# Second biases of a dense mixture of experts: from one matmul per expert and token tile to one matmul per token tile

## What was changed

The fifth matmul of each token tile and expert is gone. The sum over experts of weight times bias is the product of the weights `we` (tokens x 8) and all eight biases (8 x 128), so once in each stage TensorE turns `we` in eight transposes, ScalarE copies the result from PSUM to `weT`, TensorE multiplies each token tile of it by the biases into PSUM banks 6 and 7, and VectorE adds the two banks to `z`. The biases come in one load at the head of the queue in place of eight small ones.

```diff
--- before.py
+++ after.py
@@ -1322,7 +1322,8 @@
             w1 = sb(st, tag + "_moe_w1", [P, 2, DFF])
             w2 = sb(st, tag + "_moe_w2", [P, 2, DFF])
             b1 = sb(st, tag + "_moe_b1", [P, 2, FC])
-            b2 = sb(st, tag + "_moe_b2", [1, 2, D])
+            b2 = sb(st, tag + "_moe_b2", [E, D])
+            weT = sb(st, tag + "_weT", [E, 2, 512])
             gw = sb(st, tag + "_gate_w", [P, E])
             gb = sb(st, tag + "_gate_b", [1, E])
             iota = sb(st, tag + "_iota", [P, E])
@@ -1415,8 +1416,8 @@
                         sp.dma_start(b1[:, r, :], b1_d[e]).then_inc(up_weights[r], 16)
                         wait(sp, down_made, 2 * (e - 1))
                         sp.dma_start(w2[:, r, :], w2_d[e]).then_inc(down_weights[r], 16)
-                        sp.dma_start(b2[:, r, :], b2_d[e]).then_inc(down_weights[r], 16)
-
+
+                    sp.dma_start(b2[:, :], b2_d.rearrange("e o d -> (e o) d")).then_inc(loaded2, 16)
                     each(sp, load, between=lambda: [sp.dma_start(to, frm).then_inc(loaded, 16) for to, frm in loads])
                     wait(sp, loaded, 16 * len(loads))
 
@@ -1433,7 +1434,7 @@
                                           start=True, stop=True).then_inc(up_made, 1)
 
                     def down(e, r, i):
-                        pe.wait_ge(down_weights[r], 32 * i + 32)
+                        pe.wait_ge(down_weights[r], 16 * i + 16)
                         for t in range(TILES):
                             k = t // 4
                             if t % 4 == 0:
@@ -1442,15 +1443,30 @@
                                 wait(pe, down_read, 2 * (e - 2) + k + 1)
                             o = psum[:, 2 + 2 * r + k, (t % 4) * D:(t % 4 + 1) * D]
                             for c in range(FC):
-                                pe.matmul(o, hT[:, r, c, t * P:(t + 1) * P], w2[:, r, c * D:(c + 1) * D], start=(c == 0), stop=False)
-                            mm = pe.matmul(o, ones_row[0:1, :], b2[0:1, r, :], start=False, stop=True)
+                                mm = pe.matmul(o, hT[:, r, c, t * P:(t + 1) * P], w2[:, r, c * D:(c + 1) * D], start=(c == 0), stop=(c == FC - 1))
                             if t % 4 == 3:
                                 mm.then_inc(down_made, 1)
 
 
+                    def turn_weights():
+                        for t in range(TILES):
+                            mm = pe.transpose(psum[0:E, 6 + t // 4, (t % 4) * P:(t % 4 + 1) * P], we[:, t, :], ident[:, :])
+                        mm.then_inc(turned, 1)
+
+                    def biases():
+
+                        pe.wait_ge(loaded2, 16)
+                        pe.wait_ge(turned_out, 2)
+                        for t in range(TILES):
+                            mm = pe.matmul(psum[:, 6 + t // 4, (t % 4) * D:(t % 4 + 1) * D], weT[:, t // 4, (t % 4) * P:(t % 4 + 1) * P], b2[:, :],
+                                           start=True, stop=True)
+                        mm.then_inc(proj_made, 1)
+
                     up(0, 0, 0)
                     up(1, 1, 0)
+                    turn_weights()
                     down(0, 0, 0)
+                    biases()
                     up(2, 0, 1)
                     down(1, 1, 0)
                     with pe.Fori(1, E // 2 - 1) as i:
@@ -1475,7 +1491,12 @@
                                 act.activation(hT[:, r, c, k * 512:(k + 1) * 512], psum[:, n % 2, :], func,
                                                bias=b1[:, r, c:c + 1]).then_inc(act_done, 1)
 
-                    each(act, hidden)
+                    def copy_weights():
+                        act.wait_ge(turned, 1)
+                        for k in range(2):
+                            act.activation(weT[:, k, :], psum[0:E, 6 + k, :], ACT.Copy).then_inc(turned_out, 1)
+
+                    each(act, hidden, between=copy_weights)
 
                 @block.vector
                 def _(dve):
@@ -1491,7 +1512,15 @@
                             if t % 4 == 3:
                                 ins.then_inc(down_read, 1)
 
-                    each(dve, add)
+                    def add_biases():
+                        dve.wait_ge(proj_made, 1)
+                        dve.wait_ge(down_read, 4)
+                        for k in range(2):
+                            own = z[:, 4 * k:4 * (k + 1), :]
+                            dve.tensor_tensor(own, own, psum[:, 6 + k, :].rearrange("p (t d) -> p t d", t=4), ALU.add).then_inc(proj_read, 1)
+                        dve.wait_ge(proj_read, 2)
+
+                    each(dve, add, between=add_biases)
             clear()
 
     def add_into(a, b):
```

## The program it belongs to

```python
def top_k_experts(x, w_gate, w1, b1, w2, b2):      # L0 feed-forward: 1024 tokens, D = 128, 8 experts, 512 hidden
    probs = jax.nn.softmax(t @ w_gate, axis=-1)
    tw, ti = lax.top_k(probs, 2)
    tw = tw / jnp.sum(tw, axis=-1, keepdims=True)
    for e in range(8):
        we = jnp.sum(jnp.where(ti == e, tw, 0.0), axis=-1)
        h = jax.nn.gelu(t @ w1[e] + b1[e]) @ w2[e] + b2[e]
        out = out + we[:, None] * h
...
def top_1_experts(x, gate_w, gate_b, w1, b1, w2, b2):   # L1 feed-forward, same sizes
    top1 = jnp.argmax(xf @ gate_w.T + gate_b, axis=-1)
    for e in range(8):
        h = jax.nn.relu(xf @ w1[e].T + b1[e])
        y = h @ w2[e].T + b2[e]
        out = out + jnp.where((top1 == e)[:, None], y, 0)
...
x = x + resampler(ctx, layernorm(x), cond)            # cross-attention to 1601 context rows
x = x + L0_ffn(layernorm(x))                          # self-attention, then top_k_experts
x = x + six_layers(layernorm(x), cond, ctx)           # self-attention, cross-attention, MLP
x = x + top_1_experts(layernorm(x))
```

## The kernel as it stood

| | |
|---|---|
| time before, median of 3 | 4957.55 us (4949.28 to 4963.16) |
| the profiled execution | 4946.98 us, span 4945.1 us, mean granted clock 0.893 |
| TensorE matmul busy | 3896.0 us, 79% |
| VectorE busy | 3035.0 us, 61% |
| ScalarE busy | 2597.4 us, 53% |
| first expert stage | about 1197 to 1360 us |
| second expert stage | about 4780 to 4941 us |

### One profiled run, no edit

One profiled execution on the slowest core, in us unless ns is written; L12 is line 12 of the kernel. 1 busy time (PEld: TensorE's weight loads), 2 busy tenths in 40 slices (PEclk: granted clock), 3 DMA queues, 4 the chain that ended last, 5 costly groups with the idle time before them and its releaser, 6 DMA issues. The chain is left out here.

```text
span 4945.1 us, 85898 instructions
## 1 busy us (share of the span) xinstructions
PE 3896.0 (79%) x33100; PEld 1804.5 (36%) x33100; DVE 3035.0 (61%) x6224; ACT 2597.4 (53%) x3523; POOL 707.3 (14%) x702
## 2 busy tenths in 40 slices
PE   5999999967955886768866887668866787668879
PEld 3555555533623223322233223322233223332246
DVE  4555555553155994579744894569845895569911
ACT  3555555534242773547743674547734575537732
POOL 2323232220013001110013001120013000130000
PEclk9999999978977997879977998779978899779989
DMA  1000000011014121232124121142123221141100
GB/s 50 4 9 4 9 5 1 1 53 71 20 61 113 42 49 48 63 92 45 30 69 113 35 49 31 52 116 48 35 69 96 47 49 29 56 120 42 42 25 24
DMA packets 238815, 237.05 MB, mean 48 GB/s; under 512 B 23438, under 2 KB 209482, under 8 KB 237258
## 3 DMA queue, kind: packets, MB, share of 16 engines
q1 hardware_dynamic: 238410, 231.48, 18.1%
HBM read 137.55 MB, written 93.43 MB: 47 GB/s over the span
## 5 line engine op out<-in xcount | busy, mean ns | idle before, releaser
L1220 ACT ACTIVATE probs<-psum 128x1024 f32<-128x1024 f32 x1472 | 1468.7, 1024 | 547.4 <-PE psum L1156 537.0
L1235 DVE TENSOR_REDUCE mp<-psum 128x1 f32<-128x400 f32 (+1 forms) x3072 | 1602.3, 569 | 185.9 <-PE psum L1126 158.0
L1126 PE MATMUL psum<-kst,qst 57*128 57x400 bf16 (+1 forms) x3072 | 548.7, 352 | 372.3 <-DVE mp L1235 298.2
L1169 PE MATMUL psum<-probs,v_ctx 128*9 128x256 f32 (+1 forms) x9984 | 763.1, 385 | 1.5 <-ACT probs L1220 1.5
L1156 PE MATMUL psum<-qst,kst 57*128 57x256 bf16 (+1 forms) x5888 | 603.4, 285 | 55.7 <-ACT probs L1220 43.1
L771 DVE TENSOR_REDUCE mp<-psum 128x2 f32<-128x928 f32 (+1 forms) x256 | 287.5, 1123 | 290.5 <-PE psum L608 290.4
L310 POOL TENSOR_SCALAR rstd<-mv 128x2 f32<-128x2 f32 x84 | 18.9, 226 | 2927.4 <-DVE mv L336 2927.2
L728 ACT ACTIVATE probs<-psum 128x1024 f32<-128x1024 f32 (+1 forms) x256 | 248.3, 970 | 350.6 <-PE psum L633 349.2
L1156 PEld LDWEIGHTS psum<-qst,kst 57*128 57x128 bf16 (+1 forms) x5888 | 182.0, 97 | 665.1 <-issue 416.4
L1204 ACT ACTIVATE qst<-psum 1x512 bf16<-1x512 f32 x416 | 241.4, 580 | 298.8 <-PE psum L1142 293.7
L1248 DVE TENSOR_REDUCE nm<-psum 128x2 bf16<-128x512 f32 x448 | 290.1, 692 | 171.6 <-PE psum L1133 169.2
(11 more groups left out here) (190 smaller groups left out, 4875.5 us busy)
## 6 DMA issues: line engine op xcount, KB each, us to landing
kst<-k_ctx_parts SPq DMA_DIRECT2D x192, 350.2 KB
qst<-q_parts SPq DMA_DIRECT2D x416, 56.0 KB
k_ctx_parts<-hi_layers SPq DMA_DIRECT2D x72, 300.0 KB, 4.0
k_ctx_parts<-mid_layers SPq DMA_DIRECT2D x72, 200.0 KB, 3.5
kst<-k_self_parts SPq DMA_DIRECT2D x192, 56.0 KB
q_parts<-hi_layers SPq DMA_DIRECT2D x24, 384.0 KB, 2.6
l_moe_w<-in_L_w SPq DMA_DIRECT2D x32, 256.0 KB, 2.6
W<-in_layers SPq DMA_DIRECT2D x7, 1155.0 KB
```

The source lines that it names most:

```text
L1126: mm = pe.matmul(psum[:, bank(n + hh), 0:cut[c + 1] - cut[c]], qst[rows, r, j, qt * P:(qt + 1) * P], kst[rows, r, j, cut[c]:cut[c + 1]], s ...
L1169: mm = pe.matmul(psum[VW * c:VW * c + VC, AB, 0:S], v[0:n, b, t, 4 * quad + c, :], probs[0:n, m % NP, (2 * hh + j) * S:(2 * hh + j + 1) * ...
L1220: act.activation(probs[0:n, s % NP, :], psum[0:n, slot(("step", s)):slot(("step", s)) + 2, :].rearrange("p a n -> p (a n)"), ACT.Exp, scal ...
L1235: dve.tensor_reduce(mp[:, u % 2, 2 * j + qt, hh, c:c + 1], psum[:, bank(n + hh), 0:cut[c + 1] - cut[c]], op=ALU.max, axis=AX.X).then_inc(m ...
```

## Timing with the edit

The kernel now needs 1.7% less time.

| | before | changed |
|---|---|---|
| median | 4960.35 us (4949.28 to 4970.14, 4 runs) | 4873.75 us (4859.74 to 4881.73, 4 runs) |
| ratio | | 0.9834, 95% interval 0.9812 to 0.9855 |
| the profiled execution's span, granted clock | 4945.1 us, 0.893 | 4857.9 us, 0.897 |

The kernel is 87 us faster by the medians, 72 to 93 us by the interval. I had predicted 4917 us, a gain of 41 us, with 4903 us as the low end.

A forecast was written before the change was run, and what follows sets the result against it. TensorE was taken to bound the expert stages; 4957.5 us minus 53 for the removed bias matmuls plus 12 for additions gave 4916.5 us. It predicted 4917 us, range 4903 to 4933.

The forecast's parts named there:

- The bound: Expert stages: TensorE busy 17.00 of 17 us at clock 1.00, so what leaves its queue leaves the time.
- The hidden layer's matmuls of one expert (`up`): Expert stages: the up part, paced by ScalarE's activations, stays as it is.
- The price of one bias matmul: Token tiles of down: each bias pair holds TensorE's queue 0.415 us; removing 128 saves 53 us, passes staying at 0.136 us.
- The additions: TensorE's queue, each stage: turns 2.2 us, eight-row bias matmuls 3.3, DMA issue 0.5; 6 us a stage, 12 in all.
- The load ahead of the first weights: Head of each stage: one more DMA issue delays the first matmul by 0.5 us.
- The next experts' start: Up of expert 2 starts at nearly the same moment; turns and biases offset most of the first down's gain.
- Copies and adds off the path: ScalarE's two copies and VectorE's two adds (some 0.8 us each) fall while those engines wait for down, costing nothing.
- The clock as the danger: Both expert stages: clock 0.78 held through some 280 us costs 79 us, about 4995 us; chance of slower 0.02.

The follow-up runs named there:

- Three kernels with a faster first stage: Kernel before with bias matmuls grouped per bank, padded to 128 rows, or left out: ratios 0.9923, 0.9899 and 0.9843 against the kernel before.
- the second comparison: The unaltered changed kernel timed again in five rounds against the kernel before: 4873.59 us against 4945.39 us, ratio 0.9854 (0.9838 to 0.9870).

## Review

### Why the prediction went the right way and fell short by half

The time fell because TensorE, which bounds both expert stages, was freed of 128 bias matmuls and, with them, of 256 changes between a stationary operand of 128 rows and one of a single row; each bias matmul with its two changes had cost 0.609 us. By these parts the two stages give 72 us: 78 us less in the token tiles (128 x 0.609 us) and 5.7 us more for the new work. Counted in the traces, from a stage's first matmul to its last weighted add, they give 36 and 35 us. Timed twice, the change brought 87 us (72 to 93) and 72 us (64 to 80).

- **The bound: right.** The prediction held that TensorE is full in the stages at a granted clock of 1.00, with VectorE and ScalarE waiting for it, so that what leaves its queue leaves the time. It is still full afterwards, 17.00 of 17 us at 1.00, and VectorE's wait in the first stage fell from 142.8 to 105.7 us. The hidden layer's matmuls of one expert (`up`), which the prediction left as they were, took 7.53 us before and take 7.43, the 0.1 us being part of the change of row count that a bias matmul used to leave behind it. With the bias matmuls simply left out the kernel took 82 us less (69 to 87), where the tiles' 78 us would put it.
- **The price of one bias matmul: the step that failed.** The prediction took the distance from the start of the bias matmul's two passes to the next tile's start, 0.42 us, gave the remaining 1.09 us to the eight passes of the tile, 0.136 us each, and expected that pace to stay: 53 us in all. The pace was no pace. A plain step between passes was 0.1115 us, and the 1.09 us held six of those and two slow steps, one behind the bias pair of the tile before and one ahead of its own. With the pair gone a tile takes 0.892 us instead of 1.50, so the pair cost 0.609 us: 0.223 us for its passes and 0.385 us for the two changes of row count. That term was 78 us and not 53.
- **What the slow steps are: shown.** With the same matmuls in another order, the four one-row matmuls of a bank together and so a quarter of the changes, the kernel ran at 0.9923 of the time (0.9903 to 0.9943) and four tiles took 4.85 us instead of 6.0; inside a row of one-row passes, from the second on, the step was 0.112 us. With the bias operands padded by zeros to 128 rows and everything in its old place, it ran at 0.9899 (0.9878 to 0.9920), and a tile took 1.12 us. Neither removed a matmul. So neither the one-row pass nor the fifth matmul is slow, only the change between the two row counts. The Trainium skill says in "TensorEngine Tiling (Array Packing)", Key Properties: "Changing tiling mode (not just tile) drains the TensorE". That a one-row matmul among 128-row ones is such a change of mode is an inference, which no run here tests by itself. It would put the lost time at the changes only, and there the traces have it: in the step into the first pass of the other kind and in the step out of that pass, 0.385 us for a change there and back. The 8-row matmuls of the changed kernel behave like the one-row ones: 0.205 and 0.213 us on the way in, 0.112 us from pass to pass.
- **The additions: right in kind, TensorE's part priced twice too high.** The prediction had 5.5 us on TensorE in each stage. The eight transposes of the experts' weights took 0.88 us, 0.11 each and not 0.27: 272 ns is how long one transpose is on record from start to end, and in a row they overlap, so the distance of starts is the price. The turned biases took 1.97 us and not 3.3, since they stand together and pay for one change there and back, not eight. The load ahead of the first weights was priced at 0.5 us a stage; the first matmuls of the stages waited 8.93 and 7.69 us for their loads where they had waited 8.52 and 6.82, 0.4 and 0.9 us more. All in all about 7 us for both stages on TensorE and the queue, and not 12.
- **The next experts' start: a little off.** The prediction had the additions make up for most of what the first expert's second matmuls gain. They made up for 2.9 of some 4.8 us: the third expert's first matmul started 27.0 us into the first stage and not 28.9.
- **Copies and adds off the path: right.** ScalarE's copies took 0.58 us each while the first expert's second matmuls ran. VectorE's two adds took 0.68 us each, in the first stage at 1241.3 to 1242.6 us, while TensorE was on the next expert's hidden layer; the only wait on them was 0.2 us of VectorE itself. The distance from the first to the last weighted add fell by what TensorE saved (135.4 to 101.0 us).
- **The clock as the danger: it did not come.** It was 1.00 through the full stretches of both stages, 0.79 in the first 21 us of the first one (0.78 before), and 0.67 in the 30 us around the start of the second one, before and after.
- **The 15 us beyond the stages: not shown to be the change's.** In the first two traces the layers between the stages took 3445.9 and 3430.8 us. Over seven traces that stretch lay between 3430.8 and 3476.2 us, and the two of the changed kernel were 11 us apart. Three kernels with a faster first stage had 3458 to 3476 us of it, but in that comparison the kernel before was slower too, 4973 us instead of 4960, so this speaks only weakly against the change. The two of the changed kernel are the shortest of the seven. What speaks against it more is the second comparison, whose interval ends at 80 us. What sets the stretch was not tried, and some microseconds of it may still be the change's.

With the right price per tile and for the additions, the sum from the median before is 4957.5 - 78 + 7 = 4886.5 us, a gain of 71 us, and 13 us above both measured medians; the prediction's range, down to 4903 us, was set around a wrong term and held neither.

### What to carry to other kernels

Price a small matmul by all the steps that it disturbs, those of its neighbours too: compare a neighbour's pace beside it with the pace of the same matmul elsewhere (here 1.09 us for eight passes behind a bias matmul, 0.99 us behind the hidden layer's; 272 to 377 ns for records of one shape). A one-row bias matmul among 128-row ones cost 0.61 us, of which 0.39 us go by padding its operands with zeros to the neighbours' rows, and three quarters of that by grouping four of them, without any change of the algorithm. Batches of equal records are priced by the distance of their starts and not by how long one of them lasts.

### What the runs showed of the hardware that I had not expected

- A pair of changes in the stationary operand's row count, 128 to 1 or 8 and back, costs TensorE 0.385 us at a granted clock of 1.00: steps of 205 and 213 ns on the way in and 200 and 213 ns on the way out, in place of 111.5 ns.
- A pass with a one-row stationary operand costs no less than one with 128 rows: 112 ns from start to start in both. The Trainium skill says in "TensorE: Matmul & The Clock Gate", LDWEIGHTS, that the time to load the stationary operand goes by its columns and not its rows. The traces agree as to the rows, with 181 to 184 ns for 1x128 and 186 to 192 ns for 128x128; with 8 columns in place of 128 (the transposes' 128x8) it was 87 ns, shorter, but not in proportion.
